# An adaptive-layernorm block with attention and eight experts: another order of the last attention steps, the routing and the first expert tiles

## The diff under test

The exponentials of the last steps use fixed banks and slots (`turn`), so that the four banks of a step differ from each other and a step's first scores wait for two exponentials of the step before instead of three. Second layernorm, transposes and logits of the first two blocks are done a step earlier, the third block's transpose goes behind the last attention step, and the fourth's to the fifth expert tile. The first `gate_up` stands ahead of the last PV product. ScalarE takes the second normalisation's scale and shift for blocks 2 and 3, the exponentials of routing group 0 are placed among the last attention steps, and a small Silu ahead of the last evacuation. For group 1 the exponentials are powers of constants on POOL, which also standardises block 3. The routing chains are cut in other places among `hidden` and `combine`; three banks instead of four hold down products. The last block's result goes out in two transfers.

```diff
--- before.py
+++ after.py
@@ -53,19 +53,26 @@
 DVE_REST = (3, 4)
 ORDER = [(1, 0), (1, 1), (1, 2), (1, 3), (0, 0), (0, 1), (0, 2), (0, 3)]
 LOGITS = 4
-DOWN = (7, 5, 6, 4)
+DOWN = (7, 5, 6)
+ZONE_WIDTH = 0.1
+FALLBACK_WIDTH = 0.3
 GROUPS = 2
 GT = NT // GROUPS
 
 
-def exp_bank(k, half, lane):
-
-    return 1 + 2 * half if lane else 2 * ((k + half) % 2)
-
-
-def exp_slot(k, half, lane):
-
-    return 3 * half if half == lane else 1 + (k + half) % 2
+def turn(k, last):
+
+    return 0 if last and k > LONE else k % 2
+
+
+def exp_bank(t, half, lane):
+
+    return 1 + 2 * half if lane else 2 * ((t + half) % 2)
+
+
+def exp_slot(t, half, lane):
+
+    return 3 * half if half == lane else 1 + (t + half) % 2
 
 
 def key_tile(g, half, lane):
@@ -152,6 +159,7 @@
 
         rt = sb("rt", [P, 18, NT * E])
         rs2 = sb("rs2", [P, 8, NT])
+        bases = sb("bases", [P, 3])
         sg = sb("sg", [P, 2, BANK])
         hh = sb("hh", [P, 2, BANK])
         o_sb = sb("o_sb", [P, NT, D])
@@ -236,6 +244,11 @@
         log_mm = sem("log_mm")
         sig_in = sem("sig_in")
         sig_e = sem("sig_e")
+        sig_e_pool = sem("sig_e_pool")
+        wexp_pool = sem("wexp_pool")
+        bases_ok = sem("bases_ok")
+        silu_table = sem("silu_table")
+        mean2_ok = sem("mean2_ok")
         wexp_in = sem("wexp_in")
         wexp = sem("wexp")
         gu_mm = sem("gu_mm")
@@ -390,11 +403,17 @@
             for p in range(1, H // 2 - 1):
                 pair(p)
             pair(H // 2 - 1, last=True)
-            for i in range(NB):
-                t = slice(i * TPB, (i + 1) * TPB)
-                sp.wait_ge(comb_ok, TPB * E * (i + 1))
+            def result_out(first, end, combined):
+
+                t = slice(first, end)
+                sp.wait_ge(comb_ok, combined)
                 sp.dma_start(out[0].rearrange("(t p) d -> p t d", p=P)[:, t, :], o_sb[:, t, :]).then_inc(y_ok, 16)
-            sp.wait_ge(y_ok, 16 * NB)
+
+            for i in range(NB - 1):
+                result_out(i * TPB, (i + 1) * TPB, TPB * E * (i + 1))
+            result_out(NT - 4, NT - 2, NT * E - 2)
+            result_out(NT - 2, NT, NT * E)
+            sp.wait_ge(y_ok, 16 * (NB + 1))
 
         @block.gpsimd
         def _(pool):
@@ -530,6 +549,26 @@
                 t = slice(n * TPB, (n + 1) * TPB)
                 pool.wait_ge(stat2_ok, n + 1)
                 nc.gpsimd.tensor_tensor(rstd[:, t], var_e[:, t], mhalf[:, t], ALU.pow).then_inc(rstd2_ok, 1)
+
+            def last_standard():
+
+                pool.wait_ge(mean2_ok, 1)
+                pool.wait_ge(rstd2_ok, NB)
+                for t in range(NT - TPB, NT):
+                    nc.gpsimd.tensor_scalar(z_sb[:, t, :], x_sb[:, t, :], neg_mean[:, t:t + 1], rstd[:, t:t + 1],
+                                            ALU.add, ALU.mult).then_inc(z2_ok, 1)
+
+            def route_powers(g):
+
+                w = slice(g * GT * E, (g + 1) * GT * E)
+                pool.wait_ge(bases_ok, 3)
+                pool.wait_ge(sig_in, g + 1)
+                nc.gpsimd.tensor_tensor(rt[:, 1, w], bases[:, 0:1].broadcast_to([P, GT * E]), rt[:, 0, w],
+                                        ALU.pow).then_inc(sig_e_pool, 1)
+                pool.wait_ge(wexp_in, g + 1)
+                for i in range(2):
+                    nc.gpsimd.tensor_tensor(rt[:, 5 + i, w], bases[:, 1 + i:2 + i].broadcast_to([P, GT * E]),
+                                            rt[:, 4, w], ALU.pow).then_inc(wexp_pool, 1)
 
             def pair(p, first=False, last=False):
                 for ul in range(PAIR_UNITS):
@@ -562,6 +601,10 @@
             add_part(UNITS - 1, 1, 2)
             add_context(UNITS - 1, H - 1, NB - 1, 1)
             second_rstd(3)
+            last_standard()
+            for i, exponent in enumerate((1.0, -1.0 / ZONE_WIDTH, -1.0 / FALLBACK_WIDTH)):
+                nc.gpsimd.memset(bases[:, i:i + 1], float(np.exp(exponent))).then_inc(bases_ok, 1)
+            route_powers(1)
 
         @block.scalar
         def _(act):
@@ -648,25 +691,42 @@
                     out = pv_part[:, (ul + g - 1) % 2, :]
                 nc.scalar.copy(out, ps[:, bank, 0:P]).then_inc(ev_done, 1)
 
+            def route_sigmoid_exp():
+
+                act.wait_ge(sig_in, 1)
+                nc.scalar.activation(rt[:, 1, 0:GT * E], rt[:, 0, 0:GT * E], ACT.Exp).then_inc(sig_e, 1)
+
+            def route_weight_exps():
+
+                act.wait_ge(wexp_in, 1)
+                nc.scalar.activation(rt[:, 5, 0:GT * E], rt[:, 4, 0:GT * E], ACT.Exp, scale=-1.0 / ZONE_WIDTH).then_inc(wexp, 1)
+                nc.scalar.activation(rt[:, 6, 0:GT * E], rt[:, 4, 0:GT * E], ACT.Exp,
+                                     scale=-1.0 / FALLBACK_WIDTH).then_inc(wexp, 1)
+
             def pair(p, first=False, last=False):
                 for k in range(PAIR):
                     step = p * PAIR + k
                     if not first or k >= UNIT:
                         act.wait_ge(pv_done, step - UNIT + 1)
                     for i, (half, lane) in enumerate(((0, 0), (0, 1), (1, 0), (1, 1))):
+                        if last and k == PAIR - 1 and i == 3:
+                            route_weight_exps()
                         act.wait_ge(s_full[lane], 2 * step + half + 1)
-                        nc.scalar.activation(probs[:, NB * k % PSLOTS + exp_slot(k, half, lane), :],
-                                             ps[:, exp_bank(k, half, lane), :], ACT.Exp,
+                        nc.scalar.activation(probs[:, NB * k % PSLOTS + exp_slot(turn(k, last), half, lane), :],
+                                             ps[:, exp_bank(turn(k, last), half, lane), :], ACT.Exp,
                                              scale=SCALE).then_inc(p_done, 1)
                     if k > 0:
                         evacuate(p, k - 1, step, context_bank(k, last), first)
                     elif not first:
                         evacuate(p - 1, PAIR - 1, step, context_bank(k, last), False)
+                    if last and k == PAIR - 2:
+                        route_sigmoid_exp()
 
             pair(0, first=True)
             for p in range(1, H // 2 - 1):
                 pair(p)
             pair(H // 2 - 1, last=True)
+            nc.scalar.activation(cs[:, 5:6], cs[:, 0:1], ACT.Silu).then_inc(silu_table, 1)
             evacuate(H // 2 - 1, PAIR - 1, H * NT, SPARE, False)
 
             def silu(n):
@@ -675,19 +735,18 @@
                     act.wait_ge(h_ok, n - 1)
                 nc.scalar.activation(sg[:, n % 2, :], ps[:, 2 * (n % 2), :], ACT.Silu).then_inc(silu_done, 1)
 
-            def route_exps(g):
-                w = slice(g * GT * E, (g + 1) * GT * E)
-                act.wait_ge(sig_in, g + 1)
-                nc.scalar.activation(rt[:, 1, w], rt[:, 0, w], ACT.Exp).then_inc(sig_e, 1)
-                act.wait_ge(wexp_in, g + 1)
-                nc.scalar.activation(rt[:, 5, w], rt[:, 4, w], ACT.Exp, scale=-1.0 / 0.1).then_inc(wexp, 1)
-                nc.scalar.activation(rt[:, 6, w], rt[:, 4, w], ACT.Exp, scale=-1.0 / 0.3).then_inc(wexp, 1)
-
-            route_exps(0)
+            def second_norm(n):
+
+                act.wait_ge(zT2, n + 1)
+                nc.scalar.activation(hT[:, n * BANK:(n + 1) * BANK], ps[:, 4, :], ACT.Identity, bias=mod[:, 2:3],
+                                     scale=mod[:, 3:4]).then_inc(hT2_ok, 1)
+
             for n in range(NB * E):
                 silu(n)
-                if n == E:
-                    route_exps(1)
+                if n == 1:
+                    second_norm(2)
+                if n == 5:
+                    second_norm(3)
 
         @block.vector
         def _(dve):
@@ -876,7 +935,7 @@
 
             def route_sigmoid(g):
 
-                dve.wait_ge(sig_e, g + 1)
+                dve.wait_ge(sig_e if g == 0 else sig_e_pool, 1)
                 link(nc.vector.tensor_scalar(fl(2, g), fl(1, g), 1.0, None, ALU.add))
                 link(nc.vector.reciprocal(fl(3, g), fl(2, g)))
                 lower = float(0.5 - np.log(4.0 / 3.0))
@@ -890,7 +949,7 @@
 
             def route_zone(g):
 
-                dve.wait_ge(wexp, 2 * g + 2)
+                dve.wait_ge(wexp if g == 0 else wexp_pool, 2)
                 link(nc.vector.tensor_tensor(fl(9, g), fl(5, g), fl(7, g), ALU.mult))
                 link(nc.vector.tensor_reduce(rv(0, g), te(9, g), AX_X, ALU.add))
                 link(nc.vector.tensor_scalar(rv(1, g), rv(0, g), 1e-8, None, ALU.is_lt))
@@ -911,7 +970,7 @@
                 link(nc.vector.scalar_tensor_tensor(fl(13, g), fl(10, g), 0.0, fl(6, g), ALU.is_equal, ALU.mult))
                 route_best(g, 13, 11)
 
-            def route_weights(g):
+            def route_normalise(g):
 
                 link(nc.vector.tensor_tensor(fl(11, g), fl(11, g), fl(10, g), ALU.add))
                 link(nc.vector.tensor_tensor(fl(11, g), fl(11, g), fl(6, g), ALU.mult))
@@ -919,6 +978,9 @@
```

(114 more changed lines are left out.)

## The program it belongs to

```python
def _attn(x):                       # B=1, S=2048, D=128, H=16, HD=8
    q, k, v = x @ Wq + bq, x @ Wk + bk, x @ Wv + bv     # q and k rotated (RoPE), split in 16 heads
    probs = softmax(q @ k.T / sqrt(8))
    return probs @ v

def _routing_weights(x, Wr, temperature):               # E = 8 experts
    inh = sigmoid(x @ Wr / temperature)
    in_zone = (inh >= GOLDEN_LOWER) & (inh <= 0.5)
    dist = abs(inh - 1 / e)
    w = exp(-dist / 0.1) * in_zone
    no_expert = w.sum(-1) < 1e-08
    fb = exp(-dist / 0.3)
    fb_w = fb * (one_hot of the two largest of fb)
    fb_w = fb_w / clip(fb_w.sum(-1), 1e-08)
    w = where(no_expert, fb_w, w)
    return w / clip(w.sum(-1), 1e-08)

def _ffn(x):                                            # I = 128
    h = silu(einsum('btd,edi->beti', x, Wg)) * einsum('btd,edi->beti', x, Wu)
    return einsum('bte,betd->btd', _routing_weights(x), einsum('beti,eid->betd', h, Wd))

x = x + ga * _attn(layernorm(x) * (1 + ca) + sa)
x = x + gb * _ffn(layernorm(x) * (1 + cb) + sb)         # sa..gb: from silu(c) @ wmod
```

## The kernel as it stood

| | |
|---|---|
| median of 3 runs | 834.51 us (833.05 to 839.01) |
| the profiled execution's own time | 832.73 us |
| its span | 830.9 us |
| busy: PE, DVE, ACT, POOL | 804.3, 758.2, 613.3, 211.2 us |
| chain that ended last: PE, DVE, issue, ACT | 90%, 6%, 2%, 2% |
| PE busy in 720:730, 730:740, 740:750, 750:760 | 10.00, 8.24, 8.55, 10.00 us |
| PE busy in 760:770, 770:780, 780:790 | 8.37, 7.75, 10.00 us |
| granted clock in 720:730 and 730:740 | 0.83 and 1.00 |

### Profiler output for the unedited kernel

One profiled execution on the slowest core, in us unless ns is written; L12 is line 12 of the kernel. 1 busy time (PEld: TensorE's weight loads), 2 busy tenths in 40 slices (PEclk: granted clock), 3 DMA queues, 4 the chain that ended last, 5 costly groups with the idle time before them and its releaser, 6 DMA issues.

```text
span 830.9 us, 34639 instructions
## 1 busy us (share of the span) xinstructions
PE 804.3 (97%) x14903; PEld 462.7 (56%) x14906; DVE 758.2 (91%) x1148; ACT 613.3 (74%) x1356; POOL 211.2 (25%) x650
## 2 busy tenths in 40 slices
PE   7799999999999999999999999999999999989897
PEld 3235555555555555555555555555555555555564
DVE  7889999999999999999999999999999999577866
ACT  4428888888888888888888888888888888723121
POOL 6632223222222222222222222222222222310000
PEclk9999999999999999999999999999999999999999
DMA  5342014101010101010101010101010100000000
GB/s 187 69 131 53 21 44 96 44 21 43 21 44 20 44 20 43 20 44 21 44 20 44 20 44 20 43 21 43 21 44 21 43 21 3 3 1 14 0 13 26
DMA packets 24974, 31.14 MB, mean 37 GB/s; under 512 B 9570, under 2 KB 20580, under 8 KB 23972
## 3 DMA queue, kind: packets, MB, share of 16 engines
q1 hardware_dynamic: 23664, 28.20, 12.7%
q10 hardware_dynamic: 1156, 0.72, 0.3%
HBM read 23.14 MB, written 4.19 MB: 33 GB/s over the span
## 4 chain that ended last, share of the span: by engine, by line
PE 90%; DVE 6%; issue 2%; ACT 2%; DMA 0%; POOL 0%; POOLq 0%; DVEq 0%; ACTq 0%
PE ps L1218 34%; PE ps L1169 32%; PE ps L1122 14%; PE ps L1270 2%; PE ps L1256 2%; PE ps L1257 2%; PE ps L1066 1%; DVE o_sb L993 1%; ACT probs L658 1%; PE ps L1039 1%; PE ps L1075 1%; DVE probs L762 0%; DVE z_sb L722 0%; DVE probs L767 0%; DMA x_sb<-_attn_hidden_states_dram 0%
## 5 line engine op out<-in xcount | busy, mean ns | idle before, releaser
L802 DVE TENSOR_REDUCE m_part<-ps 128x1 f32<-128x1024 f32 x512 | 600.7, 1213 | 21.2 <-PE ps L1122 17.1
L658 ACT ACTIVATE probs<-ps 128x512 f32<-128x512 f32 x1024 | 528.8, 602 | 107.5 <-PE ps L1218 107.5
L1122 PE MATMUL ps<-moved,held 24*128 24x512 bf16 x3072 | 410.6, 377 | 0.5 <-DVE m_part L802 0.5
L1218 PE MATMUL ps<-moved,held 25*128 25x512 bf16 x3072 | 376.4, 376 | 0.8 <-ACT probs L658 0.8
L1169 PE MATMUL ps<-probs,v_head 128*32 128x128 f32 x8192 | 277.6, 276 | 1.7 <-ACT probs L658 0.4
L1169 PEld LDWEIGHTS ps<-probs,v_head 128*32 128x32 f32 x8192 | 209.0, 110 | 116.7 <-ACT probs L658 105.9
L1218 PEld LDWEIGHTS ps<-moved,held 25*128 25x128 bf16 x3072 | 146.0, 92 | 124.2 <-ACT probs L658 34.7
L497 POOL TENSOR_TENSOR acc<-acc,pv_part 128x128 f32<-128x128 f32 x192 | 87.5, 456 | 205.0 <-ACT pv_part L649 205.0
L1122 PEld LDWEIGHTS ps<-moved,held 24*128 24x128 bf16 x3072 | 106.8, 92 | 51.3 <-DVE m_part L802 15.9
L504 POOL TENSOR_TENSOR ctx_n<-ctxT,rs 128x32 f32<-128x32 f32 x64 | 15.3, 240 | 260.1 <-DVE rs L831 260.1
L676 ACT ACTIVATE sg<-ps 128x512 f32<-128x512 f32 x32 | 18.9, 597 | 65.9 <-PE ps L1257 65.8
(11 more groups left out here) (128 smaller groups left out, 310.8 us busy)
## 6 DMA issues: line engine op xcount, KB each, us to landing
moved<-q_parts_scratch SPq DMA_DIRECT2D x30, 288.0 KB
moved<-k_parts_scratch SPq DMA_DIRECT2D x30, 144.0 KB
moved<-mTs SPq DMA_DIRECT2D x256, 1.5 KB
held<-q_parts_scratch SPq DMA_DIRECT2D x120, 24.0 KB
k_parts_scratch<-parts_k SPq DMA_DIRECT2D x1, 1536.0 KB, 5.4
q_parts_scratch<-parts_q SPq DMA_DIRECT2D x4, 384.0 KB, 3.3
held<-k_parts_scratch SPq DMA_DIRECT2D x30, 48.0 KB
x_sb<-_attn_hidden_states_dram SPq DMA_DIRECT2D x4, 256.0 KB, 4.8
```

The source lines that it names most:

```text
L658: nc.scalar.activation(probs[:, NB * k % PSLOTS + exp_slot(k, half, lane), :], ps[:, exp_bank(k, half, lane), :], ACT.Exp, scale=SCALE).th ...
L802: nc.vector.tensor_reduce(m_part[:, mu // UNIT % 2, mu % UNIT, half:half + 1], ps[:, bank:bank + 2, :].rearrange("p a n -> p (a n)"), AX_X ...
L1122: ins = mm(ps[:, MB + 2 * half + lane - 2, :], held[row:row + BLOCK, b, mu % NT * P:(mu % NT + 1) * P], lanes_m(b)[row:row + BLOCK, g, hal ...
L1218: ins = mm(ps[:, exp_bank(k, half, lane), :], held[row:row + ROWS_E, b, kt * P:(kt + 1) * P], lanes_e(b)[row:row + ROWS_E, j, part, :], st ...
```

## Timing with the edit

Slower: a run takes 1.6% more time than it did.

The changed kernel took 848.83 us (median of 4 runs, 846.04 to 858.09) against 834.61 us: the ratio is 1.0165, 95% interval 1.0123 to 1.0208. The forecast of 826.5 us, with a range of 820.5 to 843, was for the other side.

The account below looks back on a forecast made before the run. TensorE and exponentials bound the last attention steps, TensorE the expert stage; 706 us stay untouched. Recoverable 2.1 and 8.5 us, less 2.6 given back, make about 8 us: 834.5 to 826.5 us, range 820.5 to 843.

Parts of the forecast that it names:

- the likeliest case: POOL's powers for routing group 1: most of the 1.02 us for 4 elements is fixed cost; forecast 826.5 us.
- the rival: POOL's power costs per element: 13 us for 64, VectorE stands about 25 us, time 848 us; chance of slower 0.21.
- the full gain of 8 us of the rest: Last 125 us: 10.6 us recoverable in attention steps and expert stage, 2.6 given back, about 8 us less.
- Last attention steps: Last seven steps, without maxima: fixed banks and the transpose moved out should recover most of 2.1 us (11.9 against 9.7).
- Expert stage without powers: 32 expert tiles: 95.5 us against 87 at TensorE's pace, so 8.5 us of stalls to remove.
- 8.5 less 2.6: Expert stage: 8.5 us of stalls, less 2.6 given back because VectorE stays crowded in the first six tiles.
- My sum: Expert stage at TensorE's pace: tiles 83.5 us, two transposes and half the logits 2.1, last tile's wait about 1.3: 87.
- The end: Last output transfer: making it smaller is worth 0.2 us at most.

## Afterwards

### Why the prediction was wrong

The main cause is the power operation on POOL. Three powers of 64 elements a partition took 10.5 us each; VectorE, whose instructions run in the order written, waited 3.1 and 13.0 us for them, TensorE behind it was idle for 3.2 and 11.6 us and then ran at half clock for parts of the next tiles. With multiplications in the place of the powers, all else as changed (the routing weights are then wrong, and only the time counts), the stretch from the first to the last hidden product fell from 103.3 to 85.6 us and the kernel took 0.9928 of the time before instead of 1.0165. With the powers alone put into the kernel before, it took 1.025.

The step that failed: I took POOL's 1.02 us for a power of 4 elements as mostly fixed cost, called this the likeliest case, and left the loss to a chance of one in five. The trace of the kernel before had other rows to hold against it, here with their shapes (busy us, then mean ns of one):

```profile
L497 POOL TENSOR_TENSOR acc<-acc,pv_part 128x128 f32<-128x128 f32 x192 | 87.5, 456 | 205.0 <-ACT pv_part L649 205.0
...
L485 POOL TENSOR_TENSOR m_rest<-m_max,m_split 128x4 f32<-128x4 f32 x64 | 12.9, 202 | 5.0
```

POOL subtracts 4 elements in 0.20 us and adds 128 in 0.46. So its start costs about 0.2 us, and 0.8 of the 1.02 us had to be the power itself. I had put that start of 0.2 us into the rival and left it out of the forecast. Three sizes now give 0.16 us an element (1.02 us for 4, about 5.4 for 32, 10.52 for 64). The Trainium skill, "GPSIMD Engine Reference", section 3.1, gives about 2.6 cycles an element for an add at 1.2 GHz, an estimate of 2.2 ns. The two rows agree: 0.25 us for 124 elements more is 2.1 ns. The power, at 0.16 us, is some 70 times that.

The strongest rival of the forecast was this mechanism, a power that costs by the element, at 848 us, and 848.83 were measured. The mechanism was right, but the closeness is partly luck, since two errors cancel. It had 13 us a power against 10.5, a wait of 25 us on VectorE against 16.1, and so a loss of 22 us where taking the powers out gave back 17.7 in the expert stage. It also took for granted the full gain of 8 us of the rest, where the traces of before and of the kernel with multiplications show 4.8.

The other terms, by the traces:

- Last attention steps: 2.1 us were to be recovered, what is left of 717.15 to 729.01 when three steps, a transpose and the logits are taken off. No wait was in it. The chain there is TensorE's work without a gap: a second transpose (0.59 us at full clock), and three rows partly or wholly at half clock, which are 1.6 us longer than the 1.40, 1.01 and 0.59 that they take at full clock:

```profile
724.45 1.73 PE ps L1218 x12
726.17 1.86 PE ps L1169 x32
728.04 0.97 PE ps L1179 x4
```

The steps did run tighter, but by little: the first three behind the last maximum took 7.3 us (708.34 to 716.23, less a transpose of 0.59) instead of 7.7 (707.90 to 715.56). Then the clock stood at 1.2 GHz for 10.2 us instead of 3.4, and two steps' scores and PV took 8.4 us instead of 4.8. The first hidden product came 0.5 us later than before, counted from the last maximum. With eight wide matmuls set between the thin ones of the logits the clock stayed at 2.4 GHz and this stretch took 24.3 us, against 28.1 on the same chip and 27.6 before.
- Expert stage without powers: the net gain was to be 8.5 less 2.6, or 5.9 us. It was 3.3 us (88.9 to 85.6) with multiplications, and 1.7 us (88.9 to 87.3) with the exponentials on ScalarE. My sum allowed 2.1 us for TensorE's other work there, with half of 1.88 us for the logits, but 1.88 is already the half that the attention steps do. Two transposes (0.59 each) and the other half of the logits (1.69 in the trace after) are 2.9. The routing pieces still cost some too: with multiplications the hidden products 10 to 19 lie 25.0 us apart, 1.5 more than nine undisturbed tiles.
- The end: the last transfer was to give 0.2 us at most, and the stretch from the last hidden product to the end of the span got 2.0 us shorter, 7.3 to 5.3. Before, two tiles of `combine` stood behind the last down product; after, one does, since the new loop keeps `combine` one tile behind and no further. That is 1.2 us; what follows the last `combine`, with the smaller transfer in it, fell from 2.8 to 2.2 us. The timeline's row of before, and of after:

```profile
825.79 2.35 DVE L993 SCALAR_TENSOR_TENSOR o_sb<-ps,rt,o_sb 128x128 f32<-128x128 f32 x8 [0.46 <-PE ps L1270]
```

```profile
840.86 1.13 DVE L1058 SCALAR_TENSOR_TENSOR o_sb<-ps,rt,o_sb 128x128 f32<-128x128 f32 x4 [0.21 <-PE ps L1332]
```

So the direction of all that isn't a power, taken together, was right: the change with its exponentials on ScalarE took 0.9911 of the time before (0.9863 to 0.9959), some 7 us less, where 8 were forecast. The traces account for 3.2 of them (0.5 later, 1.7 and 2.0 less), and the near end of the interval is 3.4. The rest may be the clock: its quickest executions, 825.5 us with a mean granted clock of 0.998, can hardly hold a stretch of 10 us at half clock, which alone would bring the mean to 0.994. That the missing half clock is what makes them quick was not shown by a trace.

### What to carry to other kernels

Moving work to an idle engine is a matter of that engine's price for this operation at this size: take it from two sizes, or take the engine's start cost from its other operations and charge the rest to the elements. Ask then who waits in order behind the result; here a helper chain whose weights were first needed four tiles later stopped the main line for 13 us, since its consumer shares VectorE's queue with the hidden products. And a stretch made tighter is judged by TensorE's granted clock too.

### What the runs showed of the hardware that was not expected

- POOL's power costs 0.16 us an element of each partition over about 0.4 us: 1.02 us for 4, about 5.4 for 32, 10.52 for 64. A multiplication of 64 took 0.29 us, ScalarE's exponential of 64 took 0.26 us and a table load 1.28.
- TensorE's clock fell to 1.2 GHz without idle before it: behind the logits (float32 matmuls of 8 columns, 16 in the trace) between attention steps without maxima it stood there for 10.2 us in each of the five profiled executions that have the change and no added matmuls, and for 3.4 us in the two that have the order of before. With eight 512-column bfloat16 matmuls among them it stayed at 2.4 GHz in the one profile taken.
- In the changed kernel's stall of 11.6 us, TensorE's clock fell some 5.3 us into the idle and came back 4.0 us after the work began again (793.9 to 797.9). Behind the stall of 3.2 us it fell only once TensorE was at work again, from 774.0 to 777.4 (the work began at 772.6).
